# A graph kernel: other lags in the pipeline of its edge pass, dense factors computed next to the mixing stage, one round of result scatters in the last sum pass

**Trace summary.** The page is one execution under the profiler, slowest core; times in us unless marked ns, Lnnn a source line. Parts: engine busy times, 40 slices in busy tenths (PEclk is TensorE's granted clock), DMA queues, the critical chain, the costliest instruction groups (busy, mean ns, idle before and its releaser), DMA issues. The chain is left out here.

```text
span 3478.7 us, 69339 instructions
## 1 busy us (share of the span) xinstructions
PE 1896.3 (55%) x9465; PEld 1132.5 (33%) x9465; DVE 2592.6 (75%) x12108; ACT 2057.2 (59%) x5035; POOL 2189.7 (63%) x2359
## 2 busy tenths in 40 slices
PE   6998555387787775777777777234333333000000
PEld 4775444244444443444444444111111111000000
DVE  8999999998898885777777777546555666555554
ACT  6998888367666764666666676325555600444443
POOL 5665666266666665666666666367666665677776
PEclk9999999799999997777777777555555555555555
DMA  3311444266666664766676666466766734222221
GB/s 117 115 22 44 110 105 108 55 179 185 184 183 179 187 179 111 171 171 167 172 173 167 169 172 166 122 151 175 200 168 174 200 94 82 74 68 71 72 75 52
DMA packets 735775, 467.16 MB, mean 134 GB/s; under 512 B 409271, under 2 KB 621554, under 8 KB 735736
## 3 DMA queue, kind: packets, MB, share of 16 engines
q1 hardware_dynamic: 635092, 321.23, 34.0%
q0 software_dynamic: 75296, 92.22, 12.7%
q10 hardware_dynamic: 25348, 53.33, 4.9%
HBM read 271.38 MB, written 197.86 MB: 135 GB/s over the span
## 5 line engine op out<-in xcount | busy, mean ns | idle before, releaser
L967 POOL DMA_INDIRECT rec<-rec_sb,pos x392 | 395.8, 1010 | 240.0 <-issue 231.8
L1659 POOL DMA_INDIRECT rows_H<-tab,at_H x424 | 403.3, 951 | 215.9 <-DVE at_H L1700 111.2
L1152 POOL DMA_INDIRECT rows_M<-x_ext,at_M x400 | 380.5, 951 | 235.8 <-issue 231.8
L1880 POOL DMA_INDIRECT out_x<-res_L,to_L x392 | 381.6, 973 | 144.4 <-issue 107.3
L1680 ACT ACTIVATE node_H<-node_H,mean,M2n 125x64 f32<-125x64 f32 x800 | 273.6, 426 | 283.6 <-issue 151.7
L1776 PE MATMUL zT_H<-ident,z_H 128*64 128x128 f32 x496 | 150.4, 407 | 452.2 <-issue 346.0
L867 PE MATMUL gps<-table,hiT 125*128 125x400 bf16 x1568 | 312.1, 344 | 82.4 <-DVE picked L801 81.3
L385 POOL DMA_INDIRECT rows_x<-in_x,at_x x196 | 189.4, 966 | 118.5 <-issue 75.1
L544 POOL DMA_INDIRECT rows_y<-in_x,at_y x196 | 188.4, 961 | 118.5 <-ACT edge_x L571 64.2
L778 DVE SCALAR_TENSOR_TENSOR eq<-srcbc,recs,mask 128x128 bf16<-128x128 f32 (+3 forms) x392 | 194.9, 553 | 68.8 <-DMA srcbc<-src_rows 68.1
L1897 ACT ACTIVATE std_L<-M_L,coef 128x2 f32<-128x2 f32 x196 | 58.0, 296 | 290.2 <-DVE M_L L1959 289.6
(11 more groups left out here) (313 smaller groups left out, 6293.3 us busy)
## 6 DMA issues: line engine op xcount, KB each, us to landing
tab<-given_M SPq DMA_DIRECT2D x98, 384.0 KB
hibc_f<-dst_hi_rows SPq DMA_DIRECT2D x98, 256.0 KB
hibc<-hi_rows SPq DMA_DIRECT2D x98, 256.0 KB
srcbc<-src_rows SPq DMA_DIRECT2D x98, 256.0 KB
tab<-given_M SPq DMA_DIRECT2D x98, 256.0 KB
own<-given_M SPq DMA_DIRECT2D x98, 256.0 KB
own_L<-own SPq DMA_DIRECT2D x196, 128.0 KB
x_ext<-wide SPq DMA_DIRECT2D x100, 241.5 KB
```

Source lines behind the costliest of these rows:

```text
L967: pool.indirect_dma_start(out=d.rec, out_offset=bass.IndirectOffsetOnAxis(ap=pos[:, s, j:j + 1], axis=0), in_=rec[:, s, j, :], in_offset=N ...
L1152: pool.indirect_dma_start(out=rows[:, s, j, :], out_offset=None, in_=d.x_ext, in_offset=bass.IndirectOffsetOnAxis(ap=at[:, s, j:j + 1], ax ...
L1659: pool.indirect_dma_start(out=rows[:, s, j, :], out_offset=None, in_=gather, in_offset=bass.IndirectOffsetOnAxis(ap=at[:, s, j:j + 1], axi ...
L1880: pool.indirect_dma_start(out=d.out, out_offset=bass.IndirectOffsetOnAxis(ap=to[:, s, j:j + 1], axis=0), in_=res[:, s, j, :], in_offset=No ...
```

**Starting point.**

| what | value |
| --- | --- |
| time, median of 3 runs | 3477.91 us (3475.8 to 3483.27) |
| the profiled execution's own time | 3480.42 us |
| its span | 3478.7 us |
| busy: TensorE / VectorE / ScalarE / GpSimd | 1896.3 / 2592.6 / 2057.2 / 2189.7 us |
| 400 gathers of the edge pass (line 1152): busy, idle ahead of them | 380.5, 235.8 us |
| 424 gathers of the five sum passes (line 1659): busy, idle ahead of them | 403.3, 215.9 us |
| 392 scatters of the results (line 1880): busy, idle ahead of them | 381.6, 144.4 us |

**Reference program.**

```python
edge_feat = jnp.concatenate([x_i, x_j - x_i], axis=1)
h = jax.nn.relu(edge_feat @ W + b)
out = jax.ops.segment_max(h, tgt, num_segments=x.shape[0], indices_are_sorted=True)
x = _layernorm(x + jnp.maximum(out, 0.0))
...
coeffs = jax.nn.softmax(W2 @ jax.nn.relu(W1 @ coeff_in + b1) + b2)   # coeff_in: means and spread of x
result, tx = coeffs[0] * x, x
for k in range(1, 6):
    tx = jax.ops.segment_sum(norm[:, None] * tx[col], row, num_segments=N)
    result = result + coeffs[k] * tx
return _layernorm(x + result)
```

**Change tried.** The steps of the edge pass get other lags and another order; the gathers run two groups behind the ids in place of one, and nearly all that follows runs one period later. `sum_rows` moves from the end of TensorE's list to its second place, and VectorE's `inverse` and `shifts` take the moments of the period before. A square root, two reciprocals and nine elementwise operations of the mixing stage move behind the edge pass's last period; the last four operations of the mixing stage move into the first round of H5. Of the 49 rounds of results, one is computed and scattered inside H1.

```diff
-            pipeline(sp, NG, NS, (0, NG - 1, load_ids), (2, LAST, load_x), (1, NG - 1, load_chunk), (7, LAST, give))
+            pipeline(sp, NG, NS, (0, NG - 1, load_ids), (1, NG - 1, load_chunk), (2, LAST, load_x), (8, LAST, give))
...
-            for t in range(2 * NS):
-                if t:
-                    gather((t - 1) // NS, (t - 1) % NS)
+            for t in range(2, 2 * NS):
+                gather((t - 2) // NS, (t - 2) % NS)
             with pool.Fori(2, NG // NS) as i:
                 for s in range(NS):
-                    gather(*((i, s - 1) if s else (i - 1, NS - 1)))
+                    gather(*((i, s - 2) if s >= 2 else (i - 1, s - 2 + NS)))
                     if s % 2 == 0:
-                        factors(i - 2, s // 2, i * NS + (s - 2))
+                        factors(i - 2, s // 2, i * NS + (s - 3))
                     else:
                         factors_kept(i - 2, s // 2)
-            gather(NG // NS - 1, NS - 1)
+            for s in range(NS - 2, NS):
+                gather(NG // NS - 1, s)
...
-            pipeline(pe, NG, NS, (3, LAST, product), (2, LAST, turn), (4, LAST, best_back), (3, LAST, combine),
-                     (4, LAST, sums_back), (3, NG - 1, sum_chunk), (6, LAST, sum_rows))
+            pipeline(pe, NG, NS, (4, LAST, product), (8, LAST, sum_rows), (3, LAST, turn), (5, LAST, best_back),
+                     (4, LAST, combine), (5, LAST, sums_back), (4, NG - 1, sum_chunk))
...
-            pipeline(act, NG, NS, (3, LAST, follow), (3, LAST, penalty), (3, LAST, far), (2, LAST, turned),
-                     (6, LAST, make_rows), (2, NG, deviation), (5, LAST, give_sums), (3, LAST, pair_turned))
+            pipeline(act, NG, NS, (4, LAST, follow), (4, LAST, penalty), (4, LAST, far), (3, LAST, turned),
+                     (7, LAST, make_rows), (4, LAST, pair_turned), (6, LAST, give_sums), (3, NG, deviation))
+            all_squares(act)
+            act.activation(chunks(k.dev), M2c, ACT.Sqrt, bias=k.eps[0:NP, :], scale=1.0 / C).then_inc(dev_done, 1)
...
-            pipeline(dve, NG, NS, (1, NG - 1, target), (2, NG - 1, mark), (3, LAST, far_factors), (5, LAST, first_layer),
-                     (2, NG - 1, far_moments), (5, LAST, row_moments), (2, NG, chunk_moments), (2, NG, moments),
-                     (3, LAST, running_max), (2, NG, inverse), (3, LAST, running_sum), (2, NG, shifts))
+            pipeline(dve, NG, NS, (2, NG - 1, target), (3, NG - 1, mark), (4, NG, inverse), (6, LAST, first_layer), (4, NG, shifts),
+                     (4, LAST, far_factors), (3, NG - 1, far_moments), (6, LAST, row_moments), (3, NG, chunk_moments),
+                     (3, NG, moments), (4, LAST, running_max), (4, LAST, running_sum))
+
+            link = Chain(dve, mch)
+            all_squares(dve)
+            dve.wait_ge(told, NG)
+            link(dve.memset(k.qs[:], 0.0))
+            by_group = lambda kept: kept[:].rearrange("p (g n) -> p g n", n=GT)
+            link(dve.tensor_scalar(by_group(tu), M2u, 1.0 / C, EPS, ALU.mult, ALU.add))
+            link(dve.reciprocal(ru[:], tu[:]))
+            link(dve.tensor_tensor(by_group(ru), by_group(ru), M2u, ALU.mult))
+            link(dve.scalar_tensor_tensor(tu[:], k.to[:, 0:ROUNDS * 4 * HT], FAR, ru[:], ALU.is_lt, ALU.mult,
+                                          accum_out=k.qrow[:]))
+            dve.wait_ge(dev_done, 1)
+            link(dve.reciprocal(k.rn[:], k.dev[:]))
+            link(dve.scalar_tensor_tensor(chunks(k.mean2), total_c, -0.5, chunks(k.rn), ALU.mult, ALU.mult))
+            link(dve.scalar_tensor_tensor(k.t[:], k.mean2[:], 1.0, k.idle[:], ALU.mult, ALU.mult, accum_out=k.qs[0:NP, 1:2]))
+            link(dve.tensor_tensor(chunks(k.M2n), M2c, chunks(k.rn), ALU.mult))
+            link(dve.tensor_tensor(k.M2n[:], k.M2n[:], k.rn[:], ALU.mult))
+            link(dve.scalar_tensor_tensor(k.t[:], k.M2n[:], 1.0, k.idle[:], ALU.mult, ALU.mult, accum_out=k.qs[0:NP, 0:1]))
+            link(dve.tensor_tensor(k.qs[:, 0:1], k.qs[:, 0:1], k.qrow[:], ALU.add))
...
-            dve.wait_ge(of_act, 4)
-            link(dve.reciprocal(t[:], dev[:]))
-            link(dve.tensor_tensor(k.M2n[:], rn[:], t[:], ALU.mult))
-            link(dve.tensor_tensor(k.mean2[:], k.mean2[:], t[:], ALU.mult))
-            link(dve.tensor_scalar(k.Ds[:, 0:used], k.Ds[:, 0:used], k.coef[:, 6:7], None, ALU.mult))
+            link(dve.tensor_copy(k.coef[:], cps[:, 0:8]))
...
+                pool.wait_ge(l_res_ready, 1)
+                for s in range(NS):
+                    pool.wait_ge(node_away[s], (chunks[1] - chunks[0]) // NS * 32)
+                for j in range(NS * HT):
+                    pool.indirect_dma_start(
+                        out=d.out, out_offset=bass.IndirectOffsetOnAxis(ap=l_to[:, j:j + 1], axis=0),
+                        in_=l_row[:, j, :], in_offset=None, bounds_check=N - 1, oob_is_err=False,
+                    ).then_inc(k.late_away, 16)
+                landed = 16 * NS * HT * (ROUNDS - late)
+                pool.wait_ge(k.late_away, landed)
...
+                act.activation(l_to[:], k.to[:, here], ACT.Copy)
+                act.wait_ge(l_M2_done, 1)
+                act.activation(l_std[:], l_M2[:], ACT.Sqrt, bias=k.coef[:, 7:8], scale=1.0 / C).then_inc(l_std_done, 1)
+                act.wait_ge(l_shift_done, 1)
+                for j in range(NS * HT):
+                    last = act.activation(l_row[:, j], l_y[:, j], ACT.Identity, scale=l_rstd[:, j:j + 1],
+                                          bias=l_shift[:, j:j + 1])
+                last.then_inc(l_res_ready, 1)
...
+            def dense_factors():
+                link = Chain(dve, made)
+                dve.wait_ge(dev_done, 1)
+                link(dve.reciprocal(k.t[:], k.dev[:]))
+                link(dve.tensor_tensor(k.M2n[:], k.rn[:], k.t[:], ALU.mult))
+                link(dve.tensor_tensor(k.mean2[:], k.mean2[:], k.t[:], ALU.mult))
+                used = ROUNDS * NS * HT
+                link(dve.tensor_scalar(k.Ds[:, 0:used], k.Ds[:, 0:used], k.coef[:, 6:7], None, ALU.mult))
+
+            def late_moments():
+                link = Chain(dve, l_chain)
+                dve.wait_ge(l_in, 32)
+                link(dve.tensor_scalar(l_D[:], k.Ds[:, here], k.coef[:, 1:2], None, ALU.mult))
+                for j in range(NS * HT):
+                    last = dve.scalar_tensor_tensor(l_y[:, j], l_y[:, j], l_D[:, j:j + 1], l_row[:, j], ALU.mult, ALU.add)
+                link(last)
+                for j in range(NS * HT):
+                    last = dve.bn_stats(l_st[:, j], l_y[:, j])
+                link(last)
+                dve.tensor_tensor(l_both[:], l_st[:, :, 2], l_st[:, :, 5], ALU.add)
+                dve.tensor_tensor(l_total[:], l_st[:, :, 1], l_st[:, :, 4], ALU.add)
+                link(dve.tensor_tensor(l_delta[:], l_st[:, :, 1], l_st[:, :, 4], ALU.subtract))
+                link(dve.scalar_tensor_tensor(l_delta[:], l_delta[:], C / 4.0, l_delta[:], ALU.mult, ALU.mult))
+                dve.tensor_tensor(l_M2[:], l_both[:], l_delta[:], ALU.add).then_inc(l_M2_done, 1)
+
+            def late_shifts():
+                dve.wait_ge(l_std_done, 1)
+                dve.reciprocal(l_rstd[:], l_std[:]).then_inc(l_chain, 1)
+                dve.wait_ge(l_chain, 6)
+                dve.scalar_tensor_tensor(l_shift[:], l_total[:], -0.5, l_rstd[:], ALU.mult, ALU.mult).then_inc(l_shift_done, 1)
...
-            return eng.value_load(k.rounds[0:1, 4:5], min_val=ROUNDS, max_val=ROUNDS + 1)
+            return eng.value_load(k.rounds[0:1, 4:5], min_val=ROUNDS - LATE, max_val=ROUNDS + 1)
```

More of the change, by code:

```diff
@@ L76 @@
 D_GT = 3
+LATE = 1
 def bc(ap, n):
@@ L155, in build @@
         k.iota = sb("iota", [P, NR], FP16)
-        k.D, k.last, k.idle = sb("D", [NP, NC]), sb("last", [NP, NC]), sb("idle", [NP, NC])
+        k.D, k.spare = sb("D", [NP, NC]), [sb("last", [P, NC]), sb("idle", [P, NC])]
+        k.last, k.idle = (t[0:NP, :] for t in k.spare)
         k.coef, k.eps, k.rounds = sb("coef", [P, 8]), sb("eps", [P, 1]), sb("rounds", [1, 8], I32)
         k.Wd, k.Wb = sb("Wd", [P, C]), sb("Wb", [EXT, 2 * C])
-        k.begun = nc.alloc_semaphore("begun")
+        k.begun, k.late_away = nc.alloc_semaphore("begun"), nc.alloc_semaphore("late_away")
         count_and_place(nc, d, k)
@@ L168, in build, with mb @@
             k.mean2, k.M2n = sb("mean2", [NP, NC]), sb("M2n", [NP, NC])
[L169 to L172, removed]
-            with nc.sbuf_tensor("ahead", [P, ROUNDS * 4 * HT * C], FP32) as k.ahead:
[L174 to L178, removed]
+            with ExitStack() as mixed:
+                def mb(name, shape):
+                    return mixed.enter_context(nc.sbuf_tensor(f"c_{name}", shape, FP32))
+                k.rn, k.dev, k.t = mb("rn", [NP, NC]), mb("dev", [NP, NC]), mb("t", [NP, NC])
+                with ExitStack() as summed:
+                    k.sums_ps = summed.enter_context(nc.psum_tensor("sums", [KN, BANK], FP32))
```

(70 more changed lines are left out.)

9 lines of the change are left out of this document (1 added, 8 removed).

**Estimate beforehand.** The edge pass was taken as bound by TensorE's in-order loop (9.2 us in a bound period), with GpSimd the floor afterwards. 3478 - 58 - 6 - 5 - 3 = 3406 us; predicted 3404 us, 8 times in 10 between 3366 and 3446.

**Outcome.** Change in run time: -1.6%.

The changed kernel took 3422.23 us in the median of 8 runs (3417.43 to 3427.93), the kernel before 3476.85 us (3473.93 to 3483.27): a ratio of 0.9842, 95% interval 0.983 to 0.9853, about 55 us less. The two profiled executions differ by 3478.7 - 3417.2 = 61.5 us of span.

A forecast was written before the change was run, and what follows sets the result against it.

The forecast's parts named there:

- The step that failed: Edge pass, TensorE's list: the row sum (about 1 us) goes into TensorE's wait for ScalarE, out of the 9.2 us loop.
- The half-clock limit: Edge pass: where the product takes 2.08 us and not 1.13, starts of TensorE's steps add up to about 8.9 us a period.
- a case that ends slower: Edge pass: clock stays low, TensorE limits at 8.9 us a period; 48 us more, less 14, 3512 us; slower: 0.05.
- GpSimd as the floor: Edge pass: after the change GpSimd alone sets the pace, needing about 7.4 us a period.
- the 7.8 assumed: Edge pass: 7.8 us a period taken, from about 8.4 us, as not all of the way to GpSimd's floor was expected.
- The edge pass's term: Edge pass: a period comes down to 7.8 us, 0.6 x 96 = 58 us less.
- Mixing: Mixing stage: about 14.7 us of VectorE work goes to the edge pass's end, where VectorE idles 9.1 us; some 6 us less.
- The second set of operations: Mixing work moved into H5, with a reciprocal of 5.15 us: hides partly under H5's gathers, 5 us less.
- The late scatters: Results and H1: eight scatters fewer save 10.7 us, most of it lost at H1's end and start; 3 us less.

**Why the prediction came out as it did.**

The forecast was 3404 us (3366 to 3446), faster; measured were 3422.23 us, 55 us less than before. The direction held and the range held the time, but one of its reasons was wrong in sign.

**The main cause of the gain** is that VectorE no longer waits for ScalarE's square root of the same period. With this step alone in the edge pass the kernel took 3405.98 us, 0.9784 of the time before; with the edge pass as before 3464.65 us, 0.9964. That is 63 us by the ratios and 54 in the edge passes of the two traces, about as much as the whole change brings. The step is three edits at once: VectorE's `inverse` and `shifts` read the moments of the period before, ScalarE takes the root at the end of its list, and its copy of the turned pairs moves up. No run separates them, but no engine waited for the copy of the turned pairs in either trace. That the root's wait is what counts is read from the waits of the two kernels, 1450 to 2050 us, first with the edge pass as before, then with the step alone:

```profile
DVE rstd_M L1435 <- ACT std_M L1337: 79.5, 42, 2.4
POOL rows_M L1177 <- issue: 157.8, 275, 4.3
PE zT_M L1265 <- DVE rows_M L1375: 53.5, 34, 4.2
```

```profile
DVE rstd_M L1435 <- ACT std_M L1337: 8.3, 21, 0.8
POOL rows_M L1177 <- issue: 122.3, 306, 3.6
PE zT_M L1265 <- DVE rows_M L1375: 49.0, 18, 4.2
```

The wait for the root falls from 79.5 us to 8.3, and GpSimd's idle time beyond the 0.30 us that each instruction has ahead of it from 75 us to 31. The way it acts is seen in the kernel before: a wait of VectorE delays the ids that it hands to GpSimd behind it (start, us, operation, idle before).

```profile
1814.10 0.25 DVE L1408 RECIPROCAL rstd_M<-std_M 128x16 f32<-128x16 f32 x1 [2.38 <-ACT std_M L1312]
...
1815.70 0.15 DVE L1344 CAST at_M<-ids_M 128x4 uint32<-128x4 f32 x1
...
1816.64 0.98 POOL L1152 DMA_INDIRECT rows_M<-x_ext,at_M  x1 [3.42 <-issue]
```

GpSimd stood idle for 3.42 us and began its gathers 0.94 us after VectorE's cast. TensorE then waits for the rows, up to 4.2 us in that kernel. Its clock falls to 1.2 GHz behind such waits: 15 of its 19 falls from 1500 to 2000 us, the other four behind an idle of 2.0 us ahead of its combine. With the step alone 20 of 63 periods are long (7.5 us and more) where 35 of 58 were, and the granted clock, as a share of 2.4 GHz, is 0.85 where it was 0.73. TensorE's waits for rows are fewer, 18 for 34, but the longest is 4.2 us in both. That the lower share of half clock follows from the fewer waits is argued from these rows; no run moved one without the other.

**The step that failed** is that the row sum, put "into the time in which TensorE waits for ScalarE", shortens the period and so helps. It does shorten it, from 6.8 to 6.3 us at full clock and from 9.1 or more to 8.87 at half, and still costs time: with the row sum put back to the end the kernel took 3399.82 us for 3422.23. That is 22 us as it stands, 30 by the ratios to the kernel before, which took 3482.7 us beside the one and 3476.85 beside the other, and 20 in the edge passes of the traces. The granted clock is 0.72 with the row sum second and 0.88 with it last, and of the periods 35 of 61 are long for 18 of 63. From 1500 to 2000 us the clock fell 12 times with the row sum second and stayed low for 3 to 41 us; with it last it fell 17 times and stayed low for 7 us, once 14. It stays low longer although TensorE shows 8.87 of 8.87 us busy in a half-clock period. The prediction's sum treated the clock as given while the change moved it. What decides how long it stays low is open: the rows do not show it, and no run isolated it.

**The half-clock limit** was sized well: the starts of TensorE's steps added up to 8.9 us, and the half-clock periods are 8.87 us. They were named as the limit of a case that ends slower; 23 of the 61 periods are of this kind in a kernel that ends faster.

**GpSimd as the floor**, at 7.4 us a period, was not reached: 8.0 us from 1500 to 2000 us, for the 7.8 assumed; with the row sum last it is 7.7. Taking GpSimd's factor gathers away did not free the pace either (3381.31 us, 7.5 us a period); that the way of one gather from its ids to the mark is as long without them is the likely reason. With each gather a period earlier too, the kernel took 3322.35 us and a period 7.0 us.

**The loads further ahead** (of ids, chunks and rows, a period earlier) got no term of their own. With the square root in its own period and the row sum last, they took the ratio from 0.9964 to 0.9889, 26 us. No row names an engine that waited for these loads, so how they act stays open.

**The edge pass's term** was -58 us, for -46 in the trace. By the edge passes of the traces the -46 is made of -54 for the square root, -10 for the loads and +20 for the row sum; the kernel with the edge pass as before has the last -2. The prediction gave no size to the loads and had the row sum with the other sign; that its term came as close is in part luck.

**Mixing**, of which one set of operations went to the end of the edge pass and a second into H5, was put at 6 and 5 us, together 11; the trace has -21.4 + 7.2 + 0.8 = -13.4. The second set of operations hid under H5's gathers almost wholly (0.8 us of 8.6), where a part of 3 or 4 us was expected to show.

**The late scatters** (one round of results computed and scattered inside H1) were put at -3 us; the trace has -10.4 + 8.0 + 1.9 = -0.5. The results are shorter by what was worked out (10.7 us), but the end of H1 takes 8.0 us more. The eight scatters are issued by 2895.8 us, before VectorE's last step, and the last has landed by 2896.9, 2.1 us after it began; and yet the results' first instruction on VectorE comes 11.85 us after that step, where it came after 3.09 before:

```profile
2896.89 0.35 DVE L1788 SCALAR_TENSOR_TENSOR ahead<-own_H,coef,backT_H 128x128 f32 x1 [0.69 <-PE backT_H L1866]
2909.09 0.07 DVE L2011 MEMSET Dc_L<- 128x8 f32 x1 [11.85 <-issue]
```

What fills the time is not the landing: the trace has a drain on GpSimd's queue from 2897.1 us on, 8.9 us long, and the other engines pass the barrier behind it. The kernel before has this drain at the end of H1 too, 11.0 us long, but there it starts at 2943.0 us, where GpSimd is at its last gathers, and ends 2 us before VectorE's last step. The late scatters kept GpSimd busy to the end of H1 and so put its drain where all engines wait for it. All that is not of the edge pass's lists, mixing, scatters and the pass's end, measured 13 us by a run with the edge pass's lists as before (3464.65 us), and 14 were expected.

**What to carry to other kernels.**

In a pipeline of engines that run fixed lists in order, first take away the wait that a list has for a result of its own period: here the step that did so was worth some 60 us, more than all else together; the wait had delayed the next gathers, and without it the clock of another engine was higher. A shorter loop is not yet a shorter time: cut the trace by periods with the granted clock beside each, since a reordering of TensorE's list that made both kinds of period shorter cost 20 to 30 us, with the long kind more frequent. Put each part of a change of this sort to the chip alone; the best of the kernels here that leave nothing out, at 3399.82 us, is the change without one of its parts. And work moved to the end of a stage can cost what it saves: here it moved an engine's drain, hidden before, to where all engines wait for it.

**What the runs showed of the hardware that was not expected.**

TensorE's clock went from 2.4 to 1.2 GHz and back all through the edge pass, about every 30 us in the kernel with the row sum last. In the changed kernel the two levels made two kinds of period (6.3 and 8.87 us), with longer ones, up to 10.4 us, where the clock fell. It stayed low for 24 us in a stretch of the changed kernel in which TensorE shows 8.87 of 8.87 us busy, and for 6.7 us in one of the kernel with the row sum last.

Of the changed kernel's 12 falls from 1500 to 2000 us, nine came behind waits of 2.4 to 3.0 us for rows, one behind an idle of 1.3 us ahead of the combine, and two with no idle longer than 1.0 us near them. With the factor gathers left out and each gather a period earlier, all eight came behind idles of 0.9 to 1.3 us ahead of the combine, and 46 such idles, 0.8 to 1.3 us long, left the clock up. With the row sum last, idles of 1.8 to 2.0 us there left it up 47 times.

GpSimd's drain at the end of H1 took 8.9 us in the changed kernel although the last scatter's landing came before it began, and 11.0 us in the kernel before. It cost nothing there, where the other engines were still at work.
